# Moving twelve transposes of the next group behind a projection of the current one

## The chip, the cores and the metric

The kernel runs on one core of one Trainium2 chip. The metric is device microseconds of one execution, as the median of the runs shown. TensorE (PE in the profile) does matmuls and transposes into PSUM, ScalarE (ACT) and VectorE (DVE) read PSUM, GpSimd (POOL) does small arithmetic on SBUF, and SyncE (SP) issues the DMAs. The engines run in their own order and meet at semaphores.

## The reference, cut to what matters

Images of 384 by 384 pixels are cut into patches of 16 by 16, and a vision tower of one layer is run on the resulting 576 positions of 32 images:

```python
h = patches(x) @ tok_w.T + tok_b                       # tokens, 512 wide
h = h + attention(layernorm(h), Wqkv, Wr, Wo, ...)      # 8 heads of 64, 32 keys each, relative positions
h = h + switch_ffn(layernorm(h), switch_w, expert_w)    # 16 experts, one chosen for each token, capacity 1382
```

Inside the attention the rows are normalised again, projected to queries, keys and values, and the attention's result is projected by `Wo` and added to its input. The switch layer needs the logits of every token (`gate` below).

## The kernel before, in words

A launch has these stages: a preparation, the tower (patches, attention, routing), a table of which token goes where (L1204), and the experts. The change is in the tower. It works on 48 groups of 3 tiles of 128 tokens. Step i (0 to 47) does the attention of group i and, in between, the patch projection of group i+1. Step 0 and step 47 are written out; steps 1 to 46 are a loop.

Products are made from pairs of fp16 numbers (`_hi` and `_lo`), so each product is three matmuls (`three`, L434 to L436).

Everything on an engine runs in the order in which it is written. The order on TensorE in one step:

- `query_key(i, 0..4)`, with `patch_bounds(i+1)` behind part 2; `position_scores`; `query_key(i, 5..7)`; `values`; `content_scores`; more `values`
- `tokenize(i+1, (0, 1))`, `attend(i)` (L557), `tokenize(i+1, (2,))`
- `project(i, (0, 1))`: tiles 0 and 1 times `Wo`, 12 matmuls of 512 columns for each tile
- `gate(i, 0)`: 32 small matmuls on `wT_hi` and `wT_lo` of group i
- `turn_u(i+1)`: 12 transposes of the next group's normalised rows `u` into PSUM (L467)
- `project(i, (2,))`: 12 matmuls for tile 2
- `gate(i, 1)`: 32 small matmuls on `attnT`
- then the next step, whose `query_key(i+1, 0)` waits first for all four `wT_lo` pieces of its group (`w_los`)

What hangs on the transposes: ScalarE copies each of the four transposed chunks to `wT_hi` (`activations_hi`, L632), and VectorE makes `wT_lo` from the same chunk and `wT_hi` (`activations_lo`, L784). `turn_u` itself waits for `u_ready`, which ScalarE gives after the third `u` tile (L626), and that waits for GpSimd's coefficients of the third token tile.

VectorE's order at the end of a step, the same before and after, is

```python
                residual(i, (0, 1))
                if not last:
                    activations_lo(i + 1)
                residual(i, (2,))
```

`residual` adds the projection to `resid` (L893, it waits for `out_mm` of its tile) and takes its statistics (L896, L900). At the start of its next step VectorE reads the logits (`take_logits`, L791), reduces a piece of the expert weights (`piece_peak`, L711) and takes the peaks of the three patch tiles of the group after next (`patch_peaks`, L740). TensorE's `patch_bounds` (L441) waits for these three peaks, and VectorE then works out the scales (L747 on). The rest of the step on VectorE is the score arithmetic, softmax and routing.

ScalarE, after `query_key(i, 0)`, normalises rows of the previous group (`normalise`, L651), which waits for coefficients that GpSimd makes from the statistics of `residual`.

Of the kernel before, what the change touches and what calls it, by code (L numbers as in the profile page):

```python
# [65 lines left out]
def hold_until(eng, waits, passed):  # L66


    for sem, value in waits:
        if not isinstance(value, int) or value > 0:  # L70
            eng.wait_ge(sem, value)
            eng.sem_inc(passed, 1)
# [254 lines left out]
def tower(nc, io, sb):  # L327

    ctx = ExitStack()
    with ctx:  # L330
# [100 lines left out]
        def _(pe):  # L431
            def three(out, a_hi, a_lo, b_hi, b_lo, first, last):

                pe.matmul(out, a_hi, b_hi, start=first, stop=False)  # L434
                pe.matmul(out, a_hi, b_lo, start=False, stop=False)  # L435
                return pe.matmul(out, a_lo, b_hi, start=False, stop=last)  # L436

            def patch_bounds(g):

                hold_until(pe, [(s["x_peaked"], TPG * g + TPG)], pe_passed)  # L440
                pe.matmul(bound_ps, sb["ones"][:], x_peaks[:], start=True, stop=True).then_inc(s["x_bound_mm"], 1)  # L441

            def tokenize(g, first, tiles):

                for t in tiles:
                    pe.wait_ge(s["x_los"], TPG * g + t + 1)
                    if t == 2:
                        pe.wait_ge(s["h_ready"], TPG * g + 1)
                    elif not first:
                        pe.wait_ge(s["v_ready"], TPG * g + t - 1)  # L450
                    for c in range(KC):
                        cols = slice(c * P, (c + 1) * P)
                        last = three(wide_ps[:, (t + 1) % 2, :], x_hi[:, t, cols], x_lo[:, t, cols],
                                     sb["tok_hi"][:, c, :], sb["tok_lo"][:, c, :], c == 0, c == KC - 1)
                    last.then_inc(s["tok_mm"], 1)
# [14 lines left out]
            def query_key(g, e):  # L470

                if e == 0:
                    pe.wait_ge(s["w_los"], DC * g + DC)
                if e >= 2:
                    pe.wait_ge(s["qk_ready"], 2 * DC * g + e - 1)
                for c in range(DC):
                    cols = slice(e * P, (e + 1) * P)
                    last = three(turn_ps[:, e % 2, 0:GTOK], sb["qkv_hi"][:, c, cols], sb["qkv_lo"][:, c, cols],
                                 wT_hi[:, c, :], wT_lo[:, c, :], c == 0, c == DC - 1)
                last.then_inc(s["qk_mm"], 1)  # L480
# [8 lines left out]
            def gate(g, part):  # L489

                if part == 0:
                    hold_until(pe, [(s["attn_los"], TPG * g + TPG)], pe_passed)
                x_hi, x_lo = ((wT_hi, wT_lo), (attnT_hi, attnT_lo))[part]
                for c in range(DC):
                    for half in (x_hi, x_lo):
                        for q in range(QUADS):
                            rows = slice(q * IMAGES, (q + 1) * IMAGES)
                            last = pe.matmul(gate_ps[rows, part, :], sb["gate_w"][:, part, c, :, :].rearrange("p a e -> p (a e)"),
                                             half[:, c, :].rearrange("p (t k) -> p t k", t=TPG)[:, :, rows],
                                             start=c == 0 and half is x_hi, stop=c == DC - 1 and half is x_lo)  # L500
                if part == 1:
                    last.then_inc(s["gate_mm"], 1)

            def position_scores(g, bank, last):

                if bank == 0:
                    hold_until(pe, [(s["qk_ready"], 2 * DC * g + DC), (s["logits_read"], g),
                                    (s["x_scaling"], X_STEPS * g + X_STEPS + 1)][:2 if last else 3], pe_passed)
                for t in range(TPG):
                    for n in (2 * bank, 2 * bank + 1):  # L510
                        at = (t * 2 + n % 2) * 2 * IMAGES
                        for q in range(QUADS):
                            toks = slice(t * P + q * IMAGES, t * P + (q + 1) * IMAGES)
                            last = pe.matmul(bd_ps[q * IMAGES:(q + 1) * IMAGES, bank, at:at + 2 * IMAGES], qT[:, n, toks],
                                             sb["rk"][:, n, :, :].rearrange("p a r -> p (a r)"), start=True, stop=True)
                last.then_inc(s["bd_mm"], 1)

            def values(g, tiles):

                for t in tiles:  # L520
                    if t == 0:
                        wait(pe, s["h2_ready"], TPG * g)
                    elif t == 2:
                        pe.wait_ge(s["v_ready"], TPG * g + 1)
                    for c in range(DC):
                        cols = slice(t * P, (t + 1) * P)
                        last = three(wide_ps[:, t % 2, :], wT_hi[:, c, cols], wT_lo[:, c, cols],
                                     sb["qkv_hi"][:, c, 2 * D:], sb["qkv_lo"][:, c, 2 * D:], c == 0, c == DC - 1)
                    last.then_inc(s["v_mm"], 1)

            def content_scores(g, bank):

                if bank == 0:
                    pe.wait_ge(s["qk_ready"], 2 * DC * g + 2 * DC)
                for t in range(TPG):
                    for n in (2 * bank, 2 * bank + 1):
                        at = (t * 2 + n % 2) * 2 * IMAGES
                        for q in range(QUADS):
                            toks = slice(t * P + q * IMAGES, t * P + (q + 1) * IMAGES)
                            last = pe.matmul(ac_ps[q * IMAGES:(q + 1) * IMAGES, bank, at:at + 2 * IMAGES]  # L540
                                             .rearrange("p (a j) -> p a j", a=2), qT[:, n, toks], kT[:, n, :, toks],
                                             start=True, stop=True)
                last.then_inc(s["ac_mm"], 1)
# [17 lines left out]
            def project(g, last_group, tiles):  # L561

                for t in tiles:
                    pe.wait_ge(s["attn_los"], TPG * g + t + 1)
                    if t == 2:
                        pe.wait_ge(s["h2_ready"], TPG * g + 1)
                    elif last_group:
                        pe.wait_ge(s["v_ready"], TPG * g + TPG)
                    else:
                        pe.wait_ge(s["h_ready"], TPG * g + TPG + t + 2)  # L570
                    for c in range(DC):
                        cols = slice(t * P, (t + 1) * P)
                        last = three(wide_ps[:, t % 2, :], attnT_hi[:, c, cols], attnT_lo[:, c, cols],
                                     sb["out_hi"][:, c, :], sb["out_lo"][:, c, :], c == 0, c == DC - 1)
                    last.then_inc(s["out_mm"], 1)

            def step(i, first, last):

                for e in range(DC + 1):
                    query_key(i, e)  # L580
                    if not last and e == 2:
                        patch_bounds(i + 1)
                position_scores(i, 0, last)
                position_scores(i, 1, last)
                query_key(i, DC + 1)
                query_key(i, DC + 2)
                query_key(i, DC + 3)
                values(i, (0,))
                content_scores(i, 0)
                content_scores(i, 1)  # L590
                values(i, (1, 2))
                if not last:
                    tokenize(i + 1, False, (0, 1))
                attend(i)
                if not last:
                    tokenize(i + 1, False, (2,))
                project(i, last, (0, 1))
                gate(i, 0)
                if not last:
                    turn_u(i + 1, False)  # L600
                project(i, last, (2,))
                gate(i, 1)

            patch_bounds(0)
            tokenize(0, True, (0, 1, 2))
            turn_u(0, True)
            step(0, True, False)
            with pe.Fori(1, GROUPS - 1) as i:
                step(i, False, False)
            step(GROUPS - 1, False, True)  # L610
            expert_peaks()

# [981 lines left out]
```

## Time and profile before

| what | value |
|---|---|
| median of the runs | 3163.59 us (3162.57 to 3164.41, 3 runs) |
| the profiled execution's own time | 3159.32 us |
| its span, first to last instruction | 3157.5 us |
| TensorE busy | 3023.2 us, 96% of the span |
| VectorE, ScalarE, GpSimd busy | 67%, 39%, 33% |
| mean granted TensorE clock | 0.990 |

Busy is the time in which an engine has an instruction in work; matmuls are pipelined and their ends are modelled, so starts are the better measure. A time in the profile counts from the start of the span.

### The profile page before, as it was taken

The page shows a single profiled execution, that of the slowest core. Times are in us where ns is not written, and L with a number is a line of the kernel's source. Part 1 is how long each engine was busy: PE and PEld are TensorE (multiplying, and loading weights), DVE is VectorE, ACT ScalarE, POOL GpSimd, SP SyncE. Part 2 cuts the span into 40 slices and gives each one's busy share as a digit, 9 for nine tenths or more (in the row PEclk, how much of TensorE's full clock was granted, in tenths as well). Part 3 has the DMA queues.
Part 4 walks back from the last instruction along what each step waited for, and adds up shares of the span by engine and source line. Part 5 has one row for each costly group of instructions (what it writes and reads, how often), then busy time and mean ns, then how long its engine had stood idle before and what let it go on. Part 6 is the DMA issues. An engine that isn't in the chain of part 4 may idle for free. (4 is left out here: it accounts for less than half of the span.)

```text
span 3157.5 us, 90987 instructions
## 1 busy us (share of the span) xinstructions
PE 3023.2 (96%) x36432; PEld 1689.3 (54%) x36432; DVE 2124.9 (67%) x4142; ACT 1226.4 (39%) x1915; POOL 1045.3 (33%) x1873
## 2 busy tenths in 40 slices
PE   4999999999999999999999999999999939999998
PEld 3555555555555555555555555555555525555554
DVE  5566667676667666666766666666666576777776
ACT  2434343444444343434344444434343442222221
POOL 0131222222222223222222222222322226876776
PEclk9999999999999999999999999999999969999999
DMA  4122232313132222223131313222231235157222
GB/s 169 51 100 93 85 110 73 114 69 109 69 109 74 104 83 95 99 78 118 70 109 69 109 69 109 76 102 88 90 106 71 85 127 200 52 182 257 54 64 69
DMA packets 148764, 312.59 MB, mean 99 GB/s; under 512 B 37772, under 2 KB 38412, under 8 KB 146160
## 3 DMA queue, kind: packets, MB, share of 16 engines
q1 hardware_dynamic: 109296, 259.40, 23.3%
q0 software_dynamic: 39424, 52.57, 5.1%
q8 instruction: 31, 0.51, 0.1%
q14 instruction: 13, 0.11, 0.0%
HBM read 219.17 MB, written 178.96 MB: 126 GB/s over the span
## 5 line engine op out<-in xcount | busy, mean ns | idle before, releaser
L434 PE MATMUL four_ps<-wT_hi,qkv_hi_sb 128*128 128x384 f16 x1536 | 501.4, 326 | 3.5 <-DVE wT_lo L784 1.2
L436 PE MATMUL four_ps<-wT_hi,qkv_lo_sb 128*128 128x384 f16 x1536 | 500.6, 326 | 0.0
L435 PE MATMUL four_ps<-wT_lo,qkv_hi_sb 128*128 128x384 f16 x1536 | 500.6, 326 | 0.0
L434 PE MATMUL wide_ps<-tok_hi_sb,x_hi 128*128 128x512 f16 x864 | 329.0, 381 | 3.6 <-DVE x_lo L763 3.6
L435 PE MATMUL wide_ps<-tok_lo_sb,x_hi 128*128 128x512 f16 x864 | 328.5, 380 | 0.0
L436 PE MATMUL wide_ps<-tok_hi_sb,x_lo 128*128 128x512 f16 x864 | 328.5, 380 | 0.0
L641 ACT ACTIVATE kT_sb<-four_ps,qkv_b_sb,down_sb 64x384 f32<-64x384 f32 x384 | 255.8, 666 | 98.1 <-PE four_ps L436 94.3
L1011 POOL TENSOR_TENSOR kept<-coef,xf_sb 128x3 f32<-128x3 f32 x48 | 9.2, 192 | 854.0 <-DVE xf_sb L820 854.0
L1390 PE MATMUL prod<-w_hi_sb,xT_hi 128*128 128x512 f16 x704 | 267.5, 380 | 0.6 <-DVE xT_lo L1342 0.6
L1391 PE MATMUL prod<-w_lo_sb,xT_hi 128*128 128x512 f16 x704 | 267.5, 380 | 0.0
L1392 PE MATMUL prod<-w_hi_sb,xT_lo 128*128 128x512 f16 x704 | 267.3, 380 | 0.0
L669 ACT ACTIVATE attnT_hi<-four_ps,qkv_b_sb 128x384 f16<-128x384 f32 x192 | 95.7, 581 | 415.4 <-PE four_ps L557 415.4
L1318 ACT ACTIVATE xT_hi<-turn 128x512 f16<-128x512 f32 x176 | 105.0, 596 | 387.1 <-PE turn L1379 387.0
L1422 POOL DMA_INDIRECT gathered_rows_sb<-token_rows,now x176 | 223.5, 1270 | 58.6 <-issue 51.1
L637 ACT ACTIVATE qT<-four_ps,qkv_b_sb,down_sb 128x384 f32<-128x384 f32 x192 | 128.0, 667 | 270.0 <-PE four_ps L436 270.0
L881 DVE SCALAR_TENSOR_TENSOR attnT_lo<-four_ps,qkv_b_sb,attnT_hi 128x128 f16<-128x128 f32 x576 | 153.3, 343 | 107.4 <-ACT attnT_hi L669 107.4
L763 DVE SCALAR_TENSOR_TENSOR x_lo<-x_raw_sb,x_scale,x_hi 128x768 f16<-128x768 f32 x144 | 145.7, 1013 | 117.1 <-ACT x_hi L620 117.1
L434 PE MATMUL wide_ps<-out_hi_sb,attnT_hi 128*128 128x512 f16 x576 | 219.0, 380 | 3.3 <-DVE attnT_lo L881 3.3
L626 ACT ACTIVATE u<-h,shift,scale 128x512 f32<-128x512 f32 x144 | 111.9, 808 | 276.8 <-POOL shift L973 276.8
L435 PE MATMUL wide_ps<-out_lo_sb,attnT_hi 128*128 128x512 f16 x576 | 218.8, 380 | 0.0
L436 PE MATMUL wide_ps<-out_hi_sb,attnT_lo 128*128 128x512 f16 x576 | 218.8, 380 | 0.0
L434 PE MATMUL wide_ps<-qkv_hi_sb,wT_hi 128*128 128x512 f16 x576 | 218.8, 380 | 0.0
(225 smaller groups left out, 6067.8 us busy)
## 6 DMA issues: line engine op xcount, KB each, us to landing
x_raw_sb<-in_patches SPq DMA_DIRECT2D x144, 384.0 KB, 5.4
token_rows<-xf_sb SPq DMA_DIRECT2D x48, 774.0 KB, 6.0
token_rows<-resid_sb SPq DMA_DIRECT2D x48, 768.0 KB, 3.6
out_rows<-resid_sb SPq DMA_DIRECT2D x48, 768.0 KB, 4.1
shift_scratch<-bd SPq DMA_DIRECT2D x48, 384.0 KB, 2.3
bd<-shift_scratch SPq DMA_DIRECT2D x192, 96.0 KB, 2.1
piece<-in_expert_pieces SPq DMA_DIRECT2D x48, 341.5 KB, 3.2
w_raw_sb<-in_expert_wT SPq DMA_DIRECT2D x16, 1024.0 KB, 5.8
```

Source lines behind the costliest of these rows:

```text
L434: pe.matmul(out, a_hi, b_hi, start=first, stop=False)
L435: pe.matmul(out, a_hi, b_lo, start=False, stop=False)
L436: return pe.matmul(out, a_lo, b_hi, start=False, stop=last)
L626: act.activation(u[:, t, :], h[:, t, :], ACT.Identity, bias=shift[:, 1, t:t + 1], scale=scale[:, 1, t:t + 1]).then_inc(s["u_ready"], 1)
L637: last = act.activation(qT[:, e, :], turn_ps[:, e % 2, 0:GTOK], ACT.Identity, bias=sb["qkv_b"][:, e:e + 1], scale=qkv_down)
L641: last = act.activation(kT[rows, e - DC, par, :], turn_ps[rows, e % 2, 0:GTOK], ACT.Identity, bias=sb["qkv_b"][rows, e:e + 1], scale=qkv_d ...
L763: dve.scalar_tensor_tensor(out=x_lo[:, t, :], in0=x_raw[:, t, :], scalar=x_scale[:, 0, t:t + 1], in1=x_hi[:, t, :], op0=ALU.mult, op1=ALU. ...
L881: last = dve.scalar_tensor_tensor(out=attnT_lo[:, c, cols].rearrange("p (q i) -> p q i", q=QUADS), in0=attended(c)[:, :, t, :], scalar=sb[ ...
L1390: pe.matmul(prod[:, k % 2, :], hi, w_hi[:, half, c, :], start=c == 0, stop=False)
L1391: pe.matmul(prod[:, k % 2, :], hi, w_lo[:, half, c, :], start=False, stop=False)
L1392: last = pe.matmul(prod[:, k % 2, :], lo, w_hi[:, half, c, :], start=False, stop=c == DC - 1)
L1422: pool.indirect_dma_start(rows[:, slot, :], None, io["rows"], bass.IndirectOffsetOnAxis(ap=now[:, half, slot:slot + 1], axis=0), bounds_ch ...
```

## The change

TensorE issues the third tile's projection of group i directly behind `gate(i, 0)`, and the twelve transposes of group i+1 behind that projection. The set of instructions is the same. No other engine's order is touched, and no wait is added or removed; the instructions keep their own waits.

```diff
@@ -596,9 +596,9 @@
                     tokenize(i + 1, False, (2,))
                 project(i, last, (0, 1))
                 gate(i, 0)
+                project(i, last, (2,))
                 if not last:
                     turn_u(i + 1, False)
-                project(i, last, (2,))
                 gate(i, 1)
```

## Rows read from the trace of the kernel before

**Rows 1.** Busy time by engine in the tower's regular stretch: length, engines, clock, DMA.
```profile
core 0: us, PE busy (x) PEld busy (x) DVE busy (x) ACT busy (x) POOL busy (x), PEclk, DMA share, GB/s
120.00:2490.00 2370.00, 2350.62 (x31699) 1311.56 (x31698) 1582.34 (x3333) 1001.84 (x1570) 600.82 (x1435) 1.00 0.25 90
```

**Rows 2.** TensorE's longest wait in that stretch: total us, times, longest.
```profile
PE four_ps L467 <- ACT u L626: 15.3, 46, 0.4
```

**Rows 3.** Timeline, end of one step: start, length, instruction, idle before and releaser.
```profile
1003.01 0.75 DVE L893 SCALAR_TENSOR_TENSOR resid_sb<-wide_ps,out_scale_sb,resid_sb 128x512 f32<-128x512 f32 x1
...
1005.10 0.82 ACT L626 ACTIVATE u<-h,shift,scale 128x512 f32<-128x512 f32 x1 [5.22 <-POOL shift L973]
...
1005.12 0.23 PE L498 MATMUL four_ps<-wT_hi,gate_w_sb 128*32 128x96 f16 x4
...
1005.97 0.87 PE L467 MATMUL four_ps<-ident_sb,u 128*128 128x128 f32 x6 [0.33 <-ACT u L626]
...
1006.56 0.87 ACT L632 ACTIVATE wT_hi<-four_ps 128x384 f16<-128x384 f32 x2 [0.64 <-PE four_ps L467]
...
1007.08 1.02 DVE L784 SCALAR_TENSOR_TENSOR wT_lo<-four_ps,wT_hi 128x384 f16<-128x384 f32 x2 [0.38 <-ACT wT_hi L632]
...
1007.34 0.38 PE L434 MATMUL wide_ps<-out_hi_sb,attnT_hi 128*128 128x512 f16 x1
...
1007.55 0.38 PE L435 MATMUL wide_ps<-out_lo_sb,attnT_hi 128*128 128x512 f16 x1
...
1008.02 1.01 DVE L784 SCALAR_TENSOR_TENSOR wT_lo<-ac_ps,wT_hi 128x384 f16<-128x384 f32 x2
...
1010.02 0.23 PE L498 MATMUL four_ps<-attnT_hi,gate_w_sb 128*32 128x96 f16 x4
...
1010.60 0.33 PE L434 MATMUL four_ps<-wT_hi,qkv_hi_sb 128*128 128x384 f16 x1
```

**Rows 4.** Timeline, the same place in the last step, which has no transposes.
```profile
2540.00 0.23 PE L498 MATMUL four_ps<-wT_hi,gate_w_sb 128*32 128x96 f16 x4
...
2540.46 0.39 PE L434 MATMUL wide_ps<-out_hi_sb,attnT_hi 128*128 128x512 f16 x1
...
2543.15 0.23 PE L498 MATMUL four_ps<-attnT_hi,gate_w_sb 128*32 128x96 f16 x4
```

**Rows 5.** Timeline, group 0, whose transposes stand directly ahead of the query product.
```profile
82.36 1.54 PE L467 MATMUL four_ps<-ident_sb,u 128*128 128x128 f32 x6 [4.82 <-ACT u L626]
...
85.10 1.20 DVE L784 SCALAR_TENSOR_TENSOR wT_lo<-ac_ps,wT_hi 128x384 f16<-128x384 f32 x2
...
86.22 0.85 DVE L711 TENSOR_REDUCE row_peaks<-piece 128x1 f32<-128x683 f32 x1
86.36 0.34 PE L434 MATMUL four_ps<-wT_hi,qkv_hi_sb 128*128 128x384 f16 x1 [1.17 <-DVE wT_lo L784]
```

**Rows 6.** Timeline, the start of the step that follows rows 3.
```profile
1010.13 0.75 DVE L893 SCALAR_TENSOR_TENSOR resid_sb<-wide_ps,out_scale_sb,resid_sb 128x512 f32<-128x512 f32 x1 [1.10 <-PE wide_ps L436]
...
1013.44 2.66 DVE L740 TENSOR_REDUCE x_peaks<-x_raw_sb 128x1 f32<-128x768 f32 x3
...
1014.97 0.65 ACT L637 ACTIVATE qT<-four_ps,qkv_b_sb,down_sb 128x384 f32<-128x384 f32 x1
...
1016.46 0.28 PE L441 MATMUL ac_ps<-x_peaks,ones_sb 128*128 128x3 f32 x2
```

**Rows 7.** Timeline, the one place where `patch_bounds` waited for the peaks.
```profile
57.98 0.94 DVE L740 TENSOR_REDUCE x_peaks<-x_raw_sb 128x1 f32<-128x768 f32 x1
...
59.07 0.56 PE L441 MATMUL ac_ps<-x_peaks,ones_sb 128*128 128x3 f32 x2 [15.43 <-DVE x_peaks L740]
```

**Rows 8.** Granted clock in two stretches, columns as in rows 1.
```profile
2578.00:2597.00 19.00, 9.58 (x108) 7.97 (x108) 17.17 (x16) 12.77 (x11) 0.00 (x0) 1.00 0.01 1
...
82.00:85.40 3.40, 2.82 (x12) 2.42 (x12) 1.41 (x3) 1.96 (x5) 0.00 (x0) 0.50 0.00 0
```

**Rows 9.** Timeline of TensorE inside the first stretch of rows 8.
```profile
2581.09 1.59 PE L1204 MATMUL table_ps<-slot_hot,lane_row 128*128 128x176 f16 x18 [1.39 <-DVE slot_hot L1240]
```

## The prediction

> **What bounds the kernel now.** I read the busy time of the regular stretch first [rows 1]. From 120 to 2490 us TensorE is busy for 2350.62 of 2370 us at the full clock (1.00), and VectorE for two thirds of it. TensorE bounds the tower, so a change there counts by what it adds to or takes from TensorE's own row of instructions. Next the view of waits, for the same engine and stretch [rows 2]: nearly all its idle time is one wait, that of the transposes for the third `u` tile, 15.3 us in 46 steps, 0.33 us each. Nothing later in a step has a wait into which a delay could vanish. Last I read the timeline at the end of a step [rows 3], where the change is, and then the start of the next one [rows 6].
>
> In rows 3 the reader is to see two things. The transposes start at 1005.97, 0.05 us after `u` is done (1005.10 + 0.82), and the query product starts at 1010.60. Between them runs a chain over two other engines: transposes, `wT_hi` on ScalarE, `wT_lo` on VectorE, which ends at 8.02 + 1.01 = 1009.03. That is 3.06 us after the first transpose. It is hidden now, with 1.57 us to spare, because TensorE has the third tile's projection to do in that time (from 1007.34 to 1010.02).
>
> **The change part by part.** All times here are starts, taken from the first matmul of `gate(i, 0)` (1005.12 in rows 3).
>
> *Before:* 1005.12 to 1010.60 is 5.48 us up to the query product.
>
> *After*, the four pieces are these.
> - `gate(i, 0)` to the projection. The last step has just this order, since it has no transposes: 2540.00 to 2540.46, 0.46 us [rows 4]. An upper bound is the step from the second gate to the query product in rows 3, 1010.02 to 1010.60, 0.58 us.
> - The projection to the transposes. No row has this pair. The projection to the gate behind it takes 1007.34 to 1010.02, 2.68 us [rows 3], and 2540.46 to 2543.15, 2.69 us [rows 4]. From below, 12 starts at the pitch of 0.21 to 0.22 us (1007.34 to 1007.55) are 2.59 us. I take 2.68. The `u` tile is ready at 1005.92, which is 0.80 us after the gate's start and long before 0.46 + 2.68 = 3.14 us, so the old wait of 0.33 us goes altogether.
> - The transposes to the end of `wT_lo`: 3.06 us. Same instructions, same banks, same order on ScalarE and VectorE.
> - The end of `wT_lo` to the query product. Group 0 shows this release, as there the transposes stand directly ahead of that product: 85.10 + 1.20 = 86.30 to 86.36, 0.06 us [rows 5].
>
> The sum is 0.46 + 2.68 + 3.06 + 0.06 = 6.26 us against 5.48: **0.78 us more in each of 47 steps, 36.7 us.** Its bounds are 0.69 (short projection) and 0.90 (slow first piece), so 32 to 42 us.
>
> Put as waits: TensorE has only the transposes (1005.97 to 1007.34, 1.37 us) and the second gate (about 0.5 us with its last matmul) to do in a chain of 3.12 us, and stands idle for about 1.2 us. A wait of 0.33 us is exchanged for one of 1.2 us.
>
> *The moved projection's own waits.* It needs `resid` of tile 0 to have freed the bank, done at 1003.01 + 0.75 = 1003.76 [rows 3], and `attnT_lo`, which the projections of the other tiles already used. It costs nothing there. If that cover were gone, it would cost what `resid` came late. It issues no DMA, and neither SyncE's nor GpSimd's queue is passed.
>
> *What is late next.* VectorE keeps its order, `wT_lo` ahead of the third `residual`. The projection's result now lies ready while VectorE stands before the transposes' chain, and `residual` starts only behind it. Before, it started 0.47 us ahead of the query product (1010.13 against 1010.60 [rows 3, 6]). After, it starts right behind `wT_lo`. In group 0 the next VectorE instruction starts 0.08 us before the recorded end of `wT_lo` (86.22 against 86.30 [rows 5]), which is 0.14 us ahead of the query product. So VectorE is 0.33 us later against TensorE than it was, and everything queued behind the third `residual` shifts with it: statistics, logits, the piece's peak, the three patch peaks.
>
> The peaks end now at 13.44 + 2.66 = 1016.10, and `patch_bounds`, which waits for them, starts at 1016.46 [rows 6]. It needs 0.14 us from the peaks' end to its matmul: 57.98 + 0.94 = 58.92 to 59.07, 0.15 in the rounded rows [rows 7]. The slack is therefore 0.22 us, less than the shift of 0.33, and TensorE waits there for 0.11 us. Its weight load and those behind it can no longer run under the matmuls ahead, which I put at 0.1 us more, an estimate from the 0.11 us pitch of the transposes (1.37 us over 12 [rows 3]), which load 128 columns of the same kind. **That is 0.2 us in 46 steps, 9.2 us.** Its bounds are nothing (if VectorE catches up) and 0.3 us, 14 us (if `residual` starts only at the end of `wT_lo`, 0.06 us ahead of the query product).
>
> The Trainium skill, page "VectorE: DVE Perf Modes", section "The DRAIN you can't avoid", says that a VectorE operation is followed by a flush of its pipeline and the next one does not start until that is over, unless it isn't held. Taken strictly this would make the shift 0.41 instead of 0.33 us, and the second wait some 4 us dearer in all; the row of group 0 with its early start speaks for the smaller.
>
> ScalarE is behind the same statistics: its `normalise` starts up to 0.41 us later, and the second `qT` behind it, which ends at 14.97 + 0.65 = 1015.62 [rows 6], ends at up to 5.02 + 0.41 = 5.43 us after the query product's start. The fourth query part, which needs it, stands directly behind `patch_bounds`, at 5.86 us or later. That is hidden, by 0.4 us; without that cover it would cost the difference. From `patch_bounds` on VectorE follows TensorE, and the rest of the step moves as a whole.
>
> **Sum.** 36.7 + 9.2 = 45.9 us. The profiled execution takes 3159.3 us and would take 3205.2. The median of the runs is 4.3 us above it, so the median goes from 3163.6 to 3209.5 us, 1.45% slower.
>
> **The rivals.**
>
> *A. The first wait alone.* VectorE catches up ahead of the peaks, or the slack there is larger than I read, and `patch_bounds` starts on time. For it: the margin is 0.1 us. Time: 3163.6 + 36.7 = 3200.3 us.
>
> *B. The clock falls.* The new idle time is 1.2 us in each step, beside transposes and small matmuls. After the 4.82 us wait of group 0 [rows 5] the clock stood at 0.50 for 3.4 us, and six of the transposes took 1.54 instead of 0.87 us [rows 3, 5, 8]. Against it: in the table stage TensorE, busy for only 9.58 of 19 us, waited 1.39 us between batches of 1.6 us and kept a clock of 1.00 [rows 8, 9], and the step here is far denser. If it fell for 3.4 us in each step, half of that is lost, 1.7 us in 47 steps or 80 us, and the time would be 3163.6 + 45.9 + 80 = 3289 us. The Trainium skill, page "Perfetto Trace Analysis", section "Matmul Optimizations", says that TensorE scales its power with its use, so that matmuls should run back to back in batches; the change breaks a batch, and by that rule this rival would come. The trace's 1.39 us gaps don't bear it out at this length.
>
> *C. Not slower: the chain shrinks.* With a chain of length c, the cost of a step is c + 3.20 - 5.48, so it breaks even at c = 2.28 us instead of 3.06. The chain would have to be stretched now by the projection that streams beside it, and be free of that afterwards. Against it: the four `wT_lo` operations alone take 1007.08 to 1009.03, 1.95 us, and the first needs transposes and a `wT_hi` ahead of it (1005.97 to 1007.08, 1.11 us), during which the projection isn't running yet [rows 3]. If only the 1.95 us were left, the cost would be 1.95 - 2.28 = -0.33 us a step, 3163.6 - 15.5 = 3148 us.
>
> *D. The change does not do what it says*, that is, the moved projection waits itself and the transposes keep their place in time. The margin at `resid` is 1005.58 - 1003.76 = 1.8 us, so I give this nothing.
>
> **How the numbers follow.** Both waits, as summed: 0.62 (3209.5 us, own range 3200 to 3220). A: 0.22. B: 0.06. C: 0.04. Left for other waits of VectorE or ScalarE that turn out late, up to 3240 us: 0.06. The predicted time is 3209 us. The bounds of both terms give 3163.6 + 32 + 0 = 3196 and 3163.6 + 42 + 14 = 3220 us; I widen this to 3190 to 3230 us for the unseen transition from projection to transposes. A measurement of this kernel can tell about 0.2%, 6.3 us. Slower: 0.94. Within 0.2%: 0.03 (half of C and a bit). Faster: 0.03.
>
> **What the profile after would show.** The wait for `u` at L467 gone in all steps but group 0's, and in its place a wait of the query product (L434 on `wT_lo` L784) of about 1.2 us, 47 times, some 57 us in all with group 0's. A wait of `patch_bounds` (L441 on `x_peaks`) of 0.1 to 0.3 us in 46 steps. The third `residual` starting behind `wT_lo` without idle time on VectorE. The clock at 1.00 through the tower. A step, from query product to query product, longer by 0.78 + 0.2 = 0.98 us. I would be wrong if the chain from transposes to `wT_lo` measured clearly under 3 us, if the clock fell, or if another wait appeared between `patch_bounds` and the next gate.

## The result, and the profile after

| | before | after |
|---|---|---|
| median of the runs | 3164.0 us (3162.57 to 3165.2, 4 runs) | 3198.17 us (3197.73 to 3202.35, 4 runs) |
| ratio | | 1.0111, 95% interval 1.0094 to 1.0129 |
| profiled execution | 3159.32 us, span 3157.5 | 3198.04 us, span 3196.2 |
| TensorE busy | 3023.2 us | 3024.0 us |

The kernel became 34 us slower by the medians and 38.7 us slower by the two profiled executions, where 45.9 us had been worked out for both. TensorE's work is the same; what grew is the time in which it stands still.

The waits of TensorE in the changed kernel, from 120 to 2520 us (total, times, longest). They answer to [rows 2].

```profile
PE four_ps L434 <- DVE wT_lo L784: 52.0, 46, 1.1
PE four_ps L557 <- issue: 1.7, 1, 1.7
```

The wait for `u` is gone from the regular steps. In its place the query product waits 1.13 us for `wT_lo` in each step.

The timeline of the changed kernel at the end of one step. It answers to [rows 3, 5].

```profile
1070.71 0.81 ACT L626 ACTIVATE u<-h,shift,scale 128x512 f32<-128x512 f32 x1 [5.26 <-POOL shift L973]
1070.72 0.23 PE L498 MATMUL four_ps<-wT_hi,gate_w_sb 128*32 128x96 f16 x4
...
1071.17 0.39 PE L434 MATMUL wide_ps<-out_hi_sb,attnT_hi 128*128 128x512 f16 x1
...
1073.78 0.82 PE L467 MATMUL four_ps<-ident_sb,u 128*128 128x128 f32 x6
...
1074.30 0.87 ACT L632 ACTIVATE wT_hi<-four_ps 128x384 f16<-128x384 f32 x2 [2.78 <-PE four_ps L467]
...
1074.83 1.02 DVE L784 SCALAR_TENSOR_TENSOR wT_lo<-four_ps,wT_hi 128x384 f16<-128x384 f32 x2 [2.52 <-ACT wT_hi L632]
...
1075.18 0.23 PE L498 MATMUL four_ps<-attnT_hi,gate_w_sb 128*32 128x96 f16 x4
...
1075.76 1.01 DVE L784 SCALAR_TENSOR_TENSOR wT_lo<-ac_ps,wT_hi 128x384 f16<-128x384 f32 x2
...
1076.69 0.74 DVE L893 SCALAR_TENSOR_TENSOR resid_sb<-wide_ps,out_scale_sb,resid_sb 128x512 f32<-128x512 f32 x1
1076.83 0.34 PE L434 MATMUL four_ps<-wT_hi,qkv_hi_sb 128*128 128x384 f16 x1 [1.13 <-DVE wT_lo L784]
```

Read down the starts: gate to projection 0.45 us, projection to transposes 2.61, transposes to the end of `wT_lo` (75.76 + 1.01 = 76.77) 2.99 (3.00 before rounding), and on to the query product 0.06. That is 6.11 us from the gate's start, where [rows 3] give 5.48. VectorE, which waited 1.10 us for the projection ahead of the third `residual` [rows 6], now starts it 0.08 us before the recorded end of `wT_lo`, 0.14 us ahead of the query product, without waiting.

The same timeline further on, where [rows 6] have the slack of 0.22 us.

```profile
1079.99 2.66 DVE L740 TENSOR_REDUCE x_peaks<-x_raw_sb 128x1 f32<-128x768 f32 x3
...
1081.52 0.65 ACT L637 ACTIVATE qT<-four_ps,qkv_b_sb,down_sb 128x384 f32<-128x384 f32 x1
...
1082.77 0.30 PEld L441 LDWEIGHTS ac_ps<-x_peaks,ones_sb 128*128 128x128 f32 x2 [0.30 <-issue]
1082.80 0.36 PE L441 MATMUL ac_ps<-x_peaks,ones_sb 128*128 128x3 f32 x2
...
1083.01 0.32 PE L434 MATMUL four_ps<-wT_hi,qkv_hi_sb 128*128 128x384 f16 x1
```

The peaks end at 1082.65, 5.82 us after the query product's start, where they ended 5.50 us after it. `patch_bounds` follows at 5.97 instead of 5.86 us. The view of waits has no entry for it, since the modelled end of the matmul ahead covers the gap; only the weight load's idle time of 0.30 us and the starts show it. The next query matmul starts 1083.01 - 1076.83 = 6.18 us after the first. In the kernel before it was 1016.60 - 1010.60 = 6.00 us:

```profile
1016.60 0.32 PE L434 MATMUL four_ps<-wT_hi,qkv_hi_sb 128*128 128x384 f16 x1
```

A whole step, from query product to query product, is 1128.89 - 1076.83 = 52.06 us in the changed kernel (first fence below) and 1061.83 - 1010.60 = 51.23 us in the kernel before (second fence; its first start is in [rows 3]).

```profile
1128.89 0.34 PE L434 MATMUL four_ps<-wT_hi,qkv_hi_sb 128*128 128x384 f16 x1 [1.13 <-DVE wT_lo L784]
```

```profile
1061.83 0.33 PE L434 MATMUL four_ps<-wT_hi,qkv_hi_sb 128*128 128x384 f16 x1
```

This step is 0.83 us longer. Over all 46 steps, from the query product of group 1 to that of group 47, the changed kernel takes 2534.38 - 139.96 = 2394.4 us and the kernel before 2496.49 - 139.45 = 2357.0 us: 37.4 us more, 0.81 a step. The first step and the stages around the tower add the other 1.3 us of the 38.7 between the two spans.

### The profile page after: what moved, and what is told of

It is laid out like the page before. It is cut to its first block and busy times, and to the rows that moved or that the text cites. A ratio compares the mean times of both kernels' runs of the same rounds, so it can differ in the third digit from the quotient of the medians.

```text
span 3196.2 us, 90987 instructions
## 1 busy us (share of the span) xinstructions
PE 3024.0 (95%) x36432; PEld 1686.2 (53%) x36432; DVE 2119.1 (66%) x4142; ACT 1226.8 (38%) x1915; POOL 1050.2 (33%) x1873
## 5 line engine op out<-in xcount | busy, mean ns | idle before, releaser
L434 PEld LDWEIGHTS four_ps<-wT_hi,qkv_hi_sb 128*128 128x128 f16 x1536 | 152.7, 99 | 156.1 <-DVE wT_lo L784 61.6
```

## The experiments

Experiments 1 to 4 are the changed kernel with one more edit, 5 to 7 split the moved projection, and 8 has the edits of 2 and 3. The run of the kernel before had a median of 3161.97 us beside the first four (7 runs) and 3161.36 us with those beside the last four (19 runs). Beside the changed kernel it was 3164.0 us, so a difference between an experiment and the changed kernel is uncertain by some 2 us. The ratios are to the kernel before.

**1. Nothing behind the transposes.** Is the loss the open chain, or the order on TensorE's own row?

```diff
                 gate(i, 0)
                 project(i, last, (2,))
+                gate(i, 1)
                 if not last:
                     turn_u(i + 1, False)
-                gate(i, 1)
```

> The changed kernel with the second gate moved ahead of the transposes too, so that TensorE has nothing left behind them. If the loss is the chain from the transposes to the last wT_lo that lies open (3.00 us less what TensorE has to do behind them), the query product comes later by the length of the gate, about 0.5 us in 47 steps: 24 us above the changed kernel, near 3222 us, with a wait on wT_lo of 1.6 us a step instead of 1.1. If the loss comes from the order on TensorE's own row (dearer transitions between projection and transposes), it stays near 3198 us. If a longer gap brings the clock down, it is 80 us or more above.

Measured: 3228.56 us, ratio 1.0208 (1.019 to 1.0225), 30 us above the changed kernel. The wait of the query product grew from 1.1 to 1.6 us:

```profile
PE four_ps L434 <- DVE wT_lo L784: 72.9, 46, 1.6
```

The timeline of one step of this kernel:

```profile
1084.58 0.23 PE L498 MATMUL four_ps<-wT_hi,gate_w_sb 128*32 128x96 f16 x4
...
1088.18 0.64 PEld L467 LDWEIGHTS four_ps<-ident_sb,u 128*128 128x128 f32 x6
1088.18 0.88 PE L467 MATMUL four_ps<-ident_sb,u 128*128 128x128 f32 x6
...
1091.30 0.34 PE L434 MATMUL four_ps<-wT_hi,qkv_hi_sb 128*128 128x384 f16 x1 [1.58 <-DVE wT_lo L784]
```

With the second gate ahead of them the transposes start 3.60 us after the first gate instead of 3.06, the chain behind them takes 3.06 us instead of 3.00, and the query product comes at 6.72 us instead of 6.11. That is 0.61 us in 47 steps, 28 us, where 24 were expected: the gate costs 0.55 us and not 0.5, and the chain is 0.06 longer. If only the order on TensorE's own row counted, this edit would cost next to nothing, as TensorE has the same work to do; but its wait for `wT_lo` grew by 0.45 us. In the 46 steps that are compared the clock stayed at 1.00. Ahead of them, in the first step, it stood at 0.50 for 10.2 us in the profiled execution, where the changed kernel had it for 3.4 (columns as in [rows 1]):

```profile
81.40:91.60 10.20, 8.07 (x29) 4.97 (x30) 5.58 (x8) 3.44 (x6) 0.25 (x2) 0.50 0.01 2
```

**2. The patch peaks first on VectorE.** Is the second term VectorE's lateness?

```diff
-                piece_peak(i)
                 if not last:
                     patch_peaks(i + 1)
+                piece_peak(i)
+                if not last:
                     patch_scales(i + 1)
```

> The changed kernel with VectorE's reduction of the expert weights' piece put behind the three patch peaks, not ahead of them. If the 0.17 us at patch_bounds is VectorE's lateness, the peaks come 0.74 us earlier, TensorE's bound starts without a wait, and 46 x 0.17 = 8 us are saved: near 3190 us. If that is a cost of the order on TensorE itself, or noise, nothing changes: 3198 us.

Measured: 3191.75 us, ratio 1.0098 (1.0082 to 1.0115), 6.4 us below the changed kernel by medians (the changed kernel's interval of 1.0094 to 1.0129 overlaps with this one, so the times alone do not show a gain). The profile does:

```profile
1073.39 1.01 DVE L784 SCALAR_TENSOR_TENSOR wT_lo<-ac_ps,wT_hi 128x384 f16<-128x384 f32 x2
...
1076.88 2.63 DVE L740 TENSOR_REDUCE x_peaks<-x_raw_sb 128x1 f32<-128x768 f32 x3
1079.43 0.85 DVE L711 TENSOR_REDUCE row_peaks<-piece 128x683 f32 x1
1080.33 0.28 PE L441 MATMUL ac_ps<-x_peaks,ones_sb 128*128 128x3 f32 x2
```

The peaks end at 1079.51, 0.82 us ahead of `patch_bounds`, which no longer has anything to wait for. It starts 80.33 - 74.40 = 5.93 us after the end of `wT_lo`, against 82.80 - 76.77 = 6.03 before this edit. The 46 steps from the first line below to the second take 2386.4 us, where the changed kernel has 2394.4. That is 8.0 us less, the price that was expected.

```profile
140.64 0.34 PE L434 MATMUL four_ps<-wT_hi,qkv_hi_sb 128*128 128x384 f16 x1 [1.13 <-DVE wT_lo L784]
...
2527.08 0.34 PE L434 MATMUL four_ps<-wT_hi,qkv_hi_sb 128*128 128x384 f16 x1 [1.13 <-DVE wT_lo L784]
```

**3. One chunk at a time.** Is the wait for all four `wT_lo` all that bounds?

```diff
-                if e == 0:
-                    pe.wait_ge(s["w_los"], DC * g + DC)
                 if e >= 2:
                     pe.wait_ge(s["qk_ready"], 2 * DC * g + e - 1)
                 for c in range(DC):
+                    if e == 0:
+                        pe.wait_ge(s["w_los"], DC * g + c + 1)
                     cols = slice(e * P, (e + 1) * P)
```

> The changed kernel with the query product's first part waiting for one wT_lo chunk at a time instead of all four at its start. If the wait for wT_lo is the only thing that bounds, it goes (the chunks come 0.47 us apart and each feeds 0.49 us of matmuls) and about 1.1 us in 47 steps are saved: near 3148 us, below the kernel before. If VectorE's row from wT_lo over the third residual and the patch peaks to patch_bounds is a second bound right behind it, patch_bounds still cannot start before 6.0 us after the last wT_lo: the wait moves from the query product to patch_bounds and the time stays near 3198 us.

Measured: 3199.01 us, ratio 1.0116 (1.01 to 1.0133). No gain: the wait changed its place. The timeline of this kernel:

```profile
1076.64 0.33 PE L434 MATMUL four_ps<-wT_hi,qkv_hi_sb 128*128 128x384 f16 x1
1076.65 1.01 DVE L784 SCALAR_TENSOR_TENSOR wT_lo<-ac_ps,wT_hi 128x384 f16<-128x384 f32 x2
...
1080.88 2.66 DVE L740 TENSOR_REDUCE x_peaks<-x_raw_sb 128x1 f32<-128x768 f32 x3
...
1083.69 0.35 PE L441 MATMUL ac_ps<-x_peaks,ones_sb 128*128 128x3 f32 x2 [1.03 <-DVE x_peaks L740]
```

The query product now starts before the last two `wT_lo` operations have. But `patch_bounds` starts 83.69 - 77.66 = 6.03 us after the end of `wT_lo`, exactly as without the edit. Right behind the first wait lies a second bound, through VectorE.

**4. The third residual ahead of `wT_lo`.** What if VectorE does what is ready first?

```diff
-                residual(i, (0, 1))
+                residual(i, (0, 1, 2))
                 if not last:
                     activations_lo(i + 1)
-                residual(i, (2,))
```

> The changed kernel with VectorE doing the third residual (sum, statistics, aggregation, about 2 us) ahead of the four wT_lo operations. The projection's result lies ready 0.3 us after the transposes start, so the residual runs until about 1.2 us after the first wT_hi is there. If the chain through VectorE sets the end, the query product comes about 1.15 us later, the 0.17 us at patch_bounds goes, and the sum is 1.0 us in 47 steps: near 3244 us. If VectorE has room there and only the wait at patch_bounds counts, it saves 8 us: near 3190 us.

Measured: 3305.6 us, ratio 1.0453 (1.0435 to 1.047), 107 us above the changed kernel where 46 were expected. Two pairs of query products in this kernel:

```profile
521.99 0.34 PE L434 MATMUL four_ps<-wT_hi,qkv_hi_sb 128*128 128x384 f16 x1 [2.11 <-DVE wT_lo L784]
...
574.85 0.34 PE L434 MATMUL four_ps<-wT_hi,qkv_hi_sb 128*128 128x384 f16 x1 [2.11 <-DVE wT_lo L784]
...
1118.44 0.34 PE L434 MATMUL four_ps<-wT_hi,qkv_hi_sb 128*128 128x384 f16 x1 [2.11 <-DVE wT_lo L784]
...
1172.98 0.34 PE L434 MATMUL four_ps<-wT_hi,qkv_hi_sb 128*128 128x384 f16 x1 [2.11 <-DVE wT_lo L784]
```

The wait is 2.11 instead of 1.13 us, 0.98 more where 1.15 were expected. The first pair is 52.86 us apart, 0.80 more than in the changed kernel: 0.98 more of wait, less the 0.17 at `patch_bounds`. That is what the chain costs here, 38 us in all. The second pair is 54.54 us apart with the same wait. The view of stretches (busy by engine, then the clock) shows why:

```profile
1009.90:1013.30 3.40, 3.40 (x12) 1.63 (x11) 3.03 (x4) 0.31 (x1) 0.00 (x0) 0.50 0.07 25
1013.30:1064.50 51.20, 49.09 (x675) 27.44 (x674) 31.07 (x69) 21.41 (x34) 13.58 (x31) 1.00 0.25 90
1064.50:1067.90 3.40, 3.40 (x13) 1.57 (x11) 2.96 (x4) 0.45 (x1) 0.00 (x0) 0.50 0.04 16
419.40:627.60 208.20, 199.86 (x2718) 111.77 (x2716) 131.95 (x284) 85.47 (x134) 52.60 (x121) 1.00 0.25 88
```

In the stretch around the first pair the clock is 1.00 throughout. In 39 of the 46 steps compared it stands at 0.50, 1.2 instead of 2.4 GHz, for 3.4 us at the end of the wait or shortly behind it, and the step is up to 54.54 - 52.86 = 1.68 us longer. Over the 39 that is 65 us, and 38 + 65 = 103 of the 107 us; the rest lies outside these steps. That is rival B of the prediction with its price of 1.7 us, in a kernel with twice the gap. The experiment refutes that VectorE has room there. Its expectation left the clock out: its size is the chain plus the clock.

**5, 6, 7. The projection split.** In these three the third projection is cut: k of its four chunks, three matmuls each, go ahead of the transposes. k = 0 is the order of the kernel before, k = 4 that of the changed one. `project` gets the range of chunks as an argument; its first part alone waits, and its last part alone gives `out_mm`. The diff shows the calls, with k for 1, 2 and 3.

```diff
                 gate(i, 0)
-                project(i, last, (2,))
+                project(i, last, (2,), (0, k))
                 if not last:
                     turn_u(i + 1, False)
+                project(i, last, (2,), (k, DC))
                 gate(i, 1)
```

> The order split: 3 of the third projection's 12 matmuls (one chunk) ahead of the transposes, 9 behind. If the chain from transposes to wT_lo with its 3.06 us to the query product is what counts, then from the first gate's start TensorE's own row is 0.46 + 0.65 + 1.37 + 2.04 + 0.58 = 5.10 us and the chain ends at 0.46 + 0.65 + 3.06 = 4.17 us, so nothing waits; the old wait for u (0.33 us) is gone too, as u is ready at 0.80 us. A step is 0.38 us shorter than in the kernel before, 18 us in all: near 3144 us. If splitting a projection costs TensorE more than the wait for u is worth, it is at or above the kernel before, 3162 us.

> The same with 6 matmuls ahead and 6 behind. By the chain TensorE's row is still 5.10 us and the chain ends at 0.46 + 1.30 + 3.06 = 4.82 us: as fast as the split at 3, near 3144 us. If each matmul moved ahead of the transposes costs the same, a third of the way from 3 to 12 (near 3198) would already show: near 3162 us.

> The same with 9 matmuls ahead and 3 behind. By the chain the query product starts at 0.46 + 1.95 + 3.06 = 5.47 us, as late as in the kernel before (5.48), while VectorE's third residual comes behind wT_lo as in the changed kernel and costs 0.17 us at patch_bounds: 3162 + 8 = 3170 us, less than 3 us of it from the first wait. If the cost grows evenly with each matmul moved ahead, from 3144 at 3 to 3198 at 12, it is near 3180 us.

| matmuls ahead of the transposes | measured us | ratio to the kernel before |
|---|---|---|
| 3 | 3141.72 | 0.9937 (0.9923 to 0.9951) |
| 6 | 3143.6 | 0.9942 (0.9927 to 0.9957) |
| 9 | 3170.07 | 1.0026 (1.0016 to 1.0036) |
| 12 (the changed kernel) | 3198.17 | 1.0111 (1.0094 to 1.0129) |

The cost is flat and then rises, which an even cost for each matmul moved cannot give. All three splits come within 3 us of what the chain gave. The split at 3, in the timeline (this kernel's line numbers are 5 higher behind the edit):

```profile
1050.64 0.81 ACT L631 ACTIVATE u<-h,shift,scale 128x512 f32<-128x512 f32 x1 [5.26 <-POOL shift L978]
1050.65 0.23 PE L498 MATMUL four_ps<-wT_hi,gate_w_sb 128*32 128x96 f16 x4
...
1051.77 0.82 PE L467 MATMUL four_ps<-ident_sb,u 128*128 128x128 f32 x6
...
1053.76 1.01 DVE L789 SCALAR_TENSOR_TENSOR wT_lo<-ac_ps,wT_hi 128x384 f16<-128x384 f32 x2
...
1055.71 0.33 PE L434 MATMUL four_ps<-wT_hi,qkv_hi_sb 128*128 128x384 f16 x1
```

`u` is done at 51.45, 0.32 us before the transposes want it, and `wT_lo` at 54.77, 0.94 us before the query product does. From the gate to the query product it is 5.06 us, 0.42 less than [rows 3]. Both waits are gone, and this version beats both kernels. With 9 ahead, the query product waits again, by 0.48 us:

```profile
1065.42 0.34 PE L434 MATMUL four_ps<-wT_hi,qkv_hi_sb 128*128 128x384 f16 x1 [0.48 <-DVE wT_lo L789]
```

**8. Chunk by chunk, and the peaks first.** Do the edits of 2 and 3 add up, or does the second bound need both?

> Both of the edits tried singly before: the query product waits for one wT_lo chunk at a time, and the piece's peak stands behind the patch peaks. If VectorE's row from wT_lo to the patch peaks is the second bound, taking 0.82 us out of it now pays, where waiting by chunks alone paid nothing: the patch peaks end 0.74 us earlier, so a step is 0.74 us shorter than in the changed kernel, 34 us: near 3164 us, 25 us below the sum of the two edits' own gains. If the two edits only add up, it is near 3192 us.

Measured: 3164.4 us, ratio 1.0009 (1.0 to 1.0018). Alone, waiting by chunks gave nothing and the peaks' order some 6 us; together they give 34 us and take back nearly the whole loss. The wait that is left, from 120 to 2440 us, stands at `patch_bounds`:

```profile
PE ac_ps L441 <- DVE x_peaks L740: 10.8, 44, 0.3
```

## Why the prediction was right, and where a size was off

- **TensorE is the bound and nothing later in the step absorbs a delay**: as predicted. The steps lengthen by 0.81 us, 37.4 us of the 38.7, with the same work on TensorE.
- **The first term, 0.78 us a step**: measured 6.11 - 5.48 = 0.63 us. The mechanism was right; the size of two pieces was off. The projection to the transposes took 2.61, not the 2.68 us that I borrowed from the projection to the gate; it came out at the lower bound of 2.59. The chain from the transposes took 3.00, not 3.06 us. Over 47 steps the term is 30 instead of 36.7 us. The bounds of 0.69 and 0.90 allowed for no shorter chain, so both they and the 32 to 42 us were missed. "Same instructions, same banks, same order" did not make it the same length, and the rows show where the 0.06 us lie. In the kernel before, the weight load of the first transpose starts together with its matmul, and the second six transposes start 1006.68 - 1005.97 = 0.71 us after the first six:

```profile
1005.97 0.64 PEld L467 LDWEIGHTS four_ps<-ident_sb,u 128*128 128x128 f32 x6 [0.48 <-ACT u L626]
...
1006.68 0.82 PE L467 MATMUL ac_ps<-ident_sb,u 128*128 128x128 f32 x6
```

In the changed kernel that weight load starts 1073.78 - 1073.56 = 0.22 us ahead of its matmul, while the projection still runs, and the second six follow the first after 1074.43 - 1073.78 = 0.65 us:

```profile
1073.56 0.79 PEld L467 LDWEIGHTS four_ps<-ident_sb,u 128*128 128x128 f32 x6
...
1074.43 0.82 PE L467 MATMUL ac_ps<-ident_sb,u 128*128 128x128 f32 x6
```

Experiment 1, where the second gate stands ahead of the transposes, has the weight load and the matmul together again (both at 1088.18) and the chain back at 3.06 us. That the hidden weight load is the cause is argued from these rows; no run changed it alone.

- **The old wait vanishes, a wait of about 1.2 us takes its place**: 1.13 us, 52.0 us in 46 steps.
- **The second term, 0.2 us at `patch_bounds`**: the next query matmul starts 6.18 us after the first instead of 6.00, so 0.18 us, 8.3 us in 46 steps. The shift of VectorE was 0.32 where 0.33 had been worked out, and its early start 0.08 us before the recorded end, taken from group 0, came just so. The Trainium skill, page "VectorE: DVE Perf Modes", section "The DRAIN you can't avoid", has a VectorE operation wait until the pipeline of the one before it is empty. Read strictly that would have made the shift 0.41 us; the trace's early start, by 0.08 us, agrees with the exception that the section makes for an instruction that isn't held. Experiment 2 removes the wait, and experiments 3 and 8 show that it belongs to a path of its own.
- **Rival A, the first wait alone**: its 3200.3 us is nearer to the measured 3198.17 us than the forecast of 3209. The time alone would speak for it. The starts at `patch_bounds` and experiment 2 speak against it: the second wait is there, and rival A's time is near by luck, as its 36.7 us are a first term 7 us too dear without the 8 us of the second.
- **ScalarE hidden**: the second `qT` ends at 1081.52 + 0.65 = 1082.17, 5.34 us after the query product, ahead of `patch_bounds`. Right.
- **Rival B, the clock**: not in this kernel, whose clock is 1.00 in all 46 steps from group 1 to group 47, with waits of 1.13 us. In experiment 4, with waits of 2.11 us, it fell to 0.50 in 39 steps, at the price that was worked out for it. The Trainium skill, page "Perfetto Trace Analysis", section "Matmul Optimizations", says that TensorE's power follows its use, so matmuls should run back to back. Experiment 4 agrees with it, at 54.54 us a step against 52.86; the changed kernel, whose waits are half as long, shows nothing of it.
- **Rival C, a shrinking chain**: the chain shrank by 0.06 us, not by the 0.78 that it would have needed.

The two terms give 30 + 8 = 38 us and account for the profiled difference of 38.7. The forecast of 3209 us is 11 us above the measured median. Some 7 us of that are the first term and 1 us the second. Some 4 us are the step from the profile to the median: the profiled execution of the kernel before lay 4.3 us below its median and the forecast carried this over, while that of the changed kernel lay 0.1 us below. The measured time lies inside the stated 3190 to 3230 us, but just under the 3200 to 3220 given for both waits.

## What to carry to other kernels

Work that stands behind a producer in an in-order engine is its cover: before moving it ahead, add up the chain that the producer starts on the other engines and compare it with what is left behind. The best cut can lie in the middle, as in experiments 5 and 6: a few matmuls ahead of the producer hide its own input wait, and the rest hides its consumers. Where a wait is taken away and nothing is gained, as in experiment 3, look for the next wait that the same late engine causes.

## What the runs showed of the hardware

In experiment 4 the same wait of 2.11 us in each step left the clock at 1.00 in 7 steps and brought it to 0.50 for 3.4 us in the other 39, at 1.6 to 1.7 us each. Waits of 1.13 us (the changed kernel) and 1.6 us (experiment 1) in each step left it at 1.00 in all 46. A loss much above what its chain gives can be the clock, and here the length of the step told it: 52.86 or about 54.5 us, and nothing between. What decides between the two was not tested.

The first transpose behind a projection has its weight load 0.22 us ahead of it, and the twelve are then done 0.06 us earlier than where they follow a wait or a gate (0.65 against 0.71 us from the first six to the second).
